# Second-unit weights behind a border are requested without waiting for quarter B12

## The chip, the cores and the metric

The kernel runs on all 8 cores of one Trainium2 chip. Each core computes its own share (half of one of the four sequences) and no core waits for another. The metric is the device time of the slowest core in microseconds (us).

## The reference, cut to what matters

One block of a network: x is normalised, goes through a phase memory with a two-matrix head, and beside it through a gated feed-forward net; all are added.

```python
xn = _layernorm(x)                                   # x: (4, 4096, 1024) f32
# feed-forward branch
h = silu(xn @ w1.T * s1) * (xn @ w2.T * s2)          # 1024 -> 4096
h = gelu(h @ h1.T * h1s)                             # 4096 -> 4096   stage h1
h = gelu(h @ h2.T * h2s)                             # 4096 -> 4096   stage h2
ffn = h @ w3.T * s3                                  # 4096 -> 1024   stage w3
# memory branch
magnitude = sigmoid(xn @ W_mag.T + b_mag) * 5
... cumulative sums over the sequence, phases, context (4096 wide), layer norm of it ...
a = gelu(hn @ W1.T + b1)                             # 4096 -> 2048   stage w1
attn = xn + a @ W2.T + b2                            # 2048 -> 1024   stage w2
return x + attn + ffn
```

## The kernel before, in words

A core has 2048 tokens, in two tiles t = 0 and 1 of 1024. The stages run in this order: fw0, proj0, sig0, sig1, h1-0, h2-0, w3-0, fw1, proj1, h1-1, h2-1, w3-1, w1-0, w2-0, w1-1, w2-1. The ten stages h1, h2, w3, w1, w2 (twice each) are the bulk of it, and each is a product with Strassen's scheme in Winograd's form: the weights of a stage are cut into output units (16 for h1 and h2, 8 for w1, 4 for w3 and w2), a unit has four weight blocks A11, A21, A22, A12, and seven products m1 to m7 take the place of eight. A product is 16 matmuls of 128x512 (8 in w2), all at line 1055.

**The moving side.** The activations of a stage are four quarters B11, B12, B21, B22 in the buffer `ta`, and four sums of them, T1 to T4, which VectorE (DVE) forms at line 1701. All four sums are needed for unit 0: m5 uses T1 = (B12 or its sum) - B11, m6 uses T2, m7 uses T3, m4 uses T4. T2 is formed from T1, T3 replaces B12, T4 is formed from T2. The results of a stage do not fit beside its inputs, so they are spilled to HBM (`spill_d`, or `ctxt_d` for w1) and read back at the border to the next stage by ScalarE's DMA queue, in two parts p = 0 and 1 of each quarter (line 1274, `ta<-spill_d`, 896 KB each between h1, h2 and w3; `ta<-ctxt_d`, 1024 KB each ahead of w1; 384 KB each ahead of w2). Only the last two output units of a stage stay in the buffer and need no transfer.

**When a quarter is read back.** Its slot in `ta` must be free: B11 behind m1 of the last unit, B22 behind m6, B12 behind m5, B21 behind m2.

**The order of products.** In a middle unit u: m1(u), m6(u), m4(u-1), m5(u), m3(u-1), m2(u), m7(u). In the last unit: m1, m6, m4(u-1), m5, m7, m3(u-1), m2, m4, m3. In unit 0: m1, m5, m6, m2, m7. Unit 1 begins with m1(1), m6(1).

**The weights.** They are in HBM as f32 and are converted to bf16 by the DMA. GpSimd (POOL) requests them at line 883 (`wr<-h_t`, `wr<-w_t`, 512 KB written, 1 MB read) in the order A11, A21, A22, A12, into a ring of 12 slots that also holds the sums S1 and S2 of a unit. `left` is the wait until the slot's last user is done. For unit 1 behind a border these users are in the last unit of the stage before: A11 waits for m5, A21 for m7, A22 for m3(u-1), A12 for m2.

**VectorE at a border.** Its instructions are in a fixed order: the last results of the old unit, both parts of T1 (the second waits for B12 part 1), c21 and c12 (lines 1824, 1832), T1's rest, T2, T3, then of the new stage s3 of unit 0 (line 1774), u2 (line 1788), T4, s4 (line 1780), and s1 and s2 of unit 1 (lines 1764, 1769). m6 of unit 1 needs s2 of unit 1.

**What the change touches.** POOL's loop over the stages. In it `landed_b(gpsimd, s, "B12", 1)` is POOL's wait until part 1 of quarter B12 is in the buffer; it stands ahead of unit 1 in each stage whose source is not fw. These are eight: h2, w3, w1 and w2 of both tiles.

Of the kernel before, what the change touches and what calls it, by code (L numbers as in the profile page):

```python
# [47 lines left out]
SRC = {"h1": "fw", "h2": "spill", "w3": "spill", "w1": "ctx", "w2": "spill"}  # L48
# [133 lines left out]
for _s in STAGES:  # L182
    kind, t = _s
# [110 lines left out]
def build_program():  # L294
# [85 lines left out]
    def ap(tensor, off, dims):  # L380
        return bass.AP(tensor, off, [list(d) for d in dims])
# [11 lines left out]
    def ring_all(item, n=2048):  # L393
        return WR[:, PLACE[item] * 2048:PLACE[item] * 2048 + n]
# [147 lines left out]
    def landed_b(engine, s, quarter, p):  # L542

        if EARLY[s] and p == 0:
            engine.wait_ge(ld_e[quarter], 16)
        else:
            engine.wait_ge(ld_b[quarter][p], 16 * (LT_N[s] - (1 if p == 0 and LT_N[s] > LT_EARLY else 0)))
# [4 lines left out]
    def left(engine, item):  # L552

        was = BEFORE[item]
        if was is None:
            return
        kind = was[0]
        if kind == "A11":
            engine.wait_ge(p_m["m1"], was[1] + 1)
            engine.wait_ge(v_s3, was[1] + 1)  # L560
        elif kind == "A12":
            engine.wait_ge(p_m["m2"], was[1] + 1)
            engine.wait_ge(v_s4, was[1] + 1)
        elif kind == "A21":
            engine.wait_ge(p_m["m7"], was[1] + 1)
        elif kind == "A22":
            engine.wait_ge(p_m["m4"], was[1] + 1)
        elif kind == "S1":
            engine.wait_ge(p_m["m5"], was[1] + 1)
        elif kind == "S2":  # L570
            engine.wait_ge(p_m["m3"], was[1] + 1)
        elif kind == "FW":
            _k, (_f, t), j, h = was
            engine.wait_ge(p_fw2, 64 * t + FW_ITEM_END[t, j, h] + 1)
        elif kind == "WP":
            if was[1][1] == 0 and was[2] >= 4:
                engine.wait_ge(p_fill, FILL0["sig", 1] + 4 * (was[2] - 3))
            else:
                engine.wait_ge(p_fill, FILL0[was[1]] + 4 * (was[2] + 1))
        elif was[1][0] == "fw":  # L580
            engine.wait_ge(p_fill, FILL0["proj", was[1][1]] + 32)
            if was[1][1] == 0:
                engine.wait_ge(st_xn, 16)
        else:
            engine.wait_ge(p_fill, FILL0[was[1]] + 16)
# [293 lines left out]
    @block.gpsimd  # L879
    def _(gpsimd):  # L880
        def load(item, src, row, n=2048):
            left(gpsimd, item)
            gpsimd.dma_start(out=ring_all(item, n), in_=ap(src, row * 128 * n, [[n, 128], [1, n]])  # L883
                             ).then_inc(ld_w[PLACE[item]], 16)

        def load_xn(s, i, src):
            item = ("XN", s, i)
            left(gpsimd, item)
            gpsimd.dma_start(out=ap(WR, PLACE[item] * 2048, [[WRP, 128], [TT, 2], [1, TT]]),
                             in_=ap(src, (s[1] * 8 + 2 * i) * 128 * TT, [[TT, 128], [128 * TT, 2], [1, TT]])  # L890
                             ).then_inc(ld_w[PLACE[item]], 16)

        gpsimd.wait_ge(ld_x[1], 16)
        for s in STAGES:
            kind, t = s
            if kind == "fw":
                if t:
                    gpsimd.wait_ge(st_xn, 16 * 5)
                    for i in range(4):
                        load_xn(s, i, xn_d)  # L900
                seen = []
                for j, h, _t in FW_ORDER[t]:
                    if (j, h) not in seen:
                        seen.append((j, h))
                        load(("FW", s, j, h), fw_d, j + 16 * h)
                        if t and len(seen) == 1:
                            for i in range(NRING):
                                gpsimd.wait_ge(ld_r[i], 16 * len(range(i, 16, NRING)))
            elif kind == "sig":
                gpsimd.wait_ge(st_xp, 16 * 4 * (t + 1))  # L910
                for i in range(4):
                    load_xn(s, i, xp_d)
            elif kind == "proj":
                for i in range(8):
                    load(("WP", s, i), wq_d if i < 4 else wmag_d, i % 4)
            else:
                n = 128 * N_K[kind]
                for o in range(N_OUT[kind]):
                    u = U0[s] + o
                    if o == 1 and SRC[kind] != "fw":  # L920
                        landed_b(gpsimd, s, "B12", 1)
                    for part, quad in (("A11", 0), ("A21", 2), ("A22", 3), ("A12", 1)):
                        load((part, u), wt_d[kind], 4 * o + quad, n)

# [1078 lines left out]
```

## Time and profile before

| | |
|---|---|
| median of three runs | 3263.69 us (3024.59, 3263.69, 3469.43) |
| profiled execution, its own time | 3029.28 us |
| its span on the slowest core (core 7) | 3027.7 us |
| spans of the eight cores | 2992.1 to 3027.7 us |
| TensorE (PE) busy | 2921.8 us, 97% of the span |
| VectorE busy | 1797.9 us, 59% |
| mean granted TensorE clock, core 7 | 0.989 |

The profile is of one execution, on its slowest core. A busy time is the union of an engine's instructions. An idle time is put down to what ended it. DMA queue q0 is POOL's (the weights), q10 is ScalarE's (the quarters), q1 is SyncE's (everything else). A DMA queue's share is the time of its packets over the time of 16 DMA engines.

### The profile page before, as it was taken

To read this page: it belongs to the slowest core of one execution; us is meant where nothing else is said; L and a number is where in the kernel's file an instruction comes from. 1 tells how busy PE (TensorE), PEld (TensorE's weight loads), DVE (VectorE), ACT (ScalarE), POOL (GpSimd) and SP (SyncE) were. 2 spreads that over 40 slices of the span, in tenths; PEclk is the share of its full clock that TensorE was granted. 3 is DMA by queue.
4 is the path that set the end of the run, shared out by engine and by line. 5 is a ranking of instruction groups with operands and counts; after the bars stand their busy time and mean duration, and the time that the engine had idled before them with its cause. 6 is when DMAs were issued, how large, how long until landed. Compare 5 with 4: busy or idle time off the path is not lost.

```text
span 3027.7 us, 40426 instructions; the slowest of 8 cores (2992.1 to 3027.7 us)
## 1 busy us (share of the span) xinstructions
PE 2921.8 (97%) x13504; PEld 1323.4 (44%) x13504; DVE 1797.9 (59%) x2573; ACT 910.3 (30%) x1220; POOL 254.6 (8%) x480
## 2 busy tenths in 40 slices
PE   8899999999999999989999999999999999998999
PEld 3354444444444444434444444444444444443444
DVE  7465055776776776854544777767645556347336
ACT  3364432112234341233433334423333202110110
POOL 1000000000000000100000000000000000001000
PEclk9999999999999999989999999999999999999999
DMA  9678588887977779867877777786679989869855
GB/s 217 143 150 193 145 157 186 173 167 136 204 156 147 151 149 207 209 120 160 180 163 145 146 147 149 150 198 149 126 162 202 240 197 218 178 153 213 178 108 122
DMA packets 234889, 506.62 MB, mean 167 GB/s; under 512 B 17216, under 2 KB 114624, under 8 KB 230592
## 3 DMA queue, kind: packets, MB, share of 16 engines
q0 software_dynamic: 68544, 241.20, 50.4%
q1 hardware_dynamic: 156928, 210.40, 22.1%
q10 hardware_dynamic: 9216, 52.43, 5.5%
q8 instruction: 114, 1.87, 0.2%
q14 instruction: 87, 0.71, 0.1%
HBM read 616.17 MB, written 122.68 MB: 244 GB/s over the span
## 4 chain that ended last, share of the span: by engine, by line
PE 76%; DMA 10%; DVE 7%; issue 3%; ACT 2%; SPq 1%; ACTq 0%; DVEq 0%; POOL 0%; POOLq 0%
PE ps L1055 60%; PE ps L986 9%; PE ps L1012 5%; DMA ta<-spill_d 2%; DVE ta L1701 2%; DMA spill_d<-stg 2%; DMA res_d<-att 1%; DMA wr<-w_t 1%; DMA ta<-ctxt_d 1%; ACT att L1239 1%; DMA att<-trig_d 1%; DMA att<-ctx_d 1%; DVE att L1640 1%; DVE att L1637 1%; ACT sc L1254 1%
## 5 line engine op out<-in xcount | busy, mean ns | idle before, releaser
L1055 PE MATMUL ps<-ta,wr 128*128 128x512 bf16 x10304 | 2244.0, 380 | 45.2 <-DVE ta L1701 15.8
L1055 PEld LDWEIGHTS ps<-ta,wr 128*128 128x128 bf16 x10304 | 1006.8, 98 | 1275.9 <-issue 75.9
L986 PE MATMUL ps<-wr 128*128 128x512 bf16 x2048 | 455.4, 384 | 28.4 <-DVE ta L1680 26.0
L986 PEld LDWEIGHTS ps<-wr 128*128 128x128 bf16 x2048 | 201.6, 99 | 279.5 <-issue 49.3
L1320 ACT ACTIVATE stg<-ps,cst 128x512 bf16<-128x512 f32 x168 | 114.6, 687 | 534.7 <-DVE ps L1824 279.3
L883 POOL DMA_DIRECT2D wr<-h_t x256 | 135.5, 530 | 1452.2 <-PE ps L1055 1215.9
L1788 DVE TENSOR_TENSOR sc<-ps,sc 128x512 f32<-128x512 f32 x96 | 66.3, 690 | 280.1 <-PE ps L1055 255.6
L1680 DVE SCALAR_TENSOR_TENSOR ta<-ps,cst,sc 128x512 bf16<-128x512 f32 x128 | 92.5, 748 | 191.8 <-ACT sc L1254 118.1
L1310 ACT ACTIVATE sc<-ps 128x512 f32<-128x512 f32 x96 | 56.8, 591 | 446.6 <-PE ps L1055 446.6
L1832 DVE TENSOR_TENSOR ps<-ps,sc 128x512 f32<-128x512 f32 x96 | 66.9, 697 | 205.6 <-PE ps L1055 205.4
L1012 PE MATMUL ps<-wr 128*128 128x512 bf16 x768 | 166.1, 379 | 2.4 <-DVE ta L1680 2.4
L1764 DVE TENSOR_TENSOR wr<-wr 128x2048 bf16<-128x2048 bf16 (+1 forms) x96 | 112.5, 1172 | 77.8 <-DMA wr<-h_t 69.3
L1701 DVE TENSOR_TENSOR ta<-ta 128x3584 bf16<-128x3584 bf16 (+3 forms) x88 | 128.8, 1511 | 41.8 <-DMA ta<-spill_d 28.3
L1795 DVE TENSOR_TENSOR sc<-ps,sc 128x512 f32<-128x512 f32 x96 | 66.0, 687 | 124.8 <-PE ps L1055 122.0
L1824 DVE TENSOR_TENSOR ps<-ps,sc 128x512 f32<-128x512 f32 x96 | 67.0, 698 | 116.2 <-PE ps L1055 116.2
L1239 ACT ACTIVATE att<-att,cst 128x512 bf16<-128x512 bf16 x128 | 93.7, 802 | 105.7 <-DVE att L1640 105.7
L883 POOL DMA_DIRECT2D wr<-w_t x128 | 67.7, 531 | 686.0 <-PE ps L1055 411.1
L1769 DVE TENSOR_TENSOR wr<-wr 128x2048 bf16<-128x2048 bf16 (+1 forms) x96 | 113.4, 1181 | 16.0 <-PE ps L1012 5.7
L1012 PEld LDWEIGHTS ps<-wr 128*128 128x128 bf16 x768 | 75.0, 98 | 93.4 <-issue 3.3
L1774 DVE TENSOR_TENSOR wr<-wr 128x2048 bf16<-128x2048 bf16 (+1 forms) x96 | 112.7, 1174 | 0.0
L1780 DVE TENSOR_TENSOR wr<-wr 128x2048 bf16<-128x2048 bf16 (+1 forms) x96 | 112.4, 1171 | 0.0
L1254 ACT ACTIVATE sc<-ps,cst 128x512 f32<-128x512 f32 x128 | 82.7, 678 | 95.9 <-PE ps L986 95.7
(149 smaller groups left out, 1735.8 us busy)
## 6 DMA issues: line engine op xcount, KB each, us to landing
wr<-h_t POOLq DMA_DIRECT2D x256, 512.0 KB, 8.9
wr<-w_t POOLq DMA_DIRECT2D x96, 512.0 KB, 9.0
spill_d<-stg SPq DMA_DIRECT2D x68, 512.0 KB, 11.8
wr<-fw_t POOLq DMA_DIRECT2D x64, 512.0 KB, 7.9
ta<-spill_d ACTq DMA_DIRECT2D x32, 896.0 KB, 13.5
ctx_d<-att SPq DMA_DIRECT2D x32, 512.0 KB, 8.6
att<-ctx_d SPq DMA_DIRECT2D x32, 512.0 KB, 11.8
ctxt_d<-att SPq DMA_DIRECT2D x32, 512.0 KB, 7.9
```

The lines of the kernel that those rows point to most:

```text
L883: gpsimd.dma_start(out=ring_all(item, n), in_=ap(src, row * 128 * n, [[n, 128], [1, n]])).then_inc(ld_w[PLACE[item]], 16)
L986: ins = tensor.matmul(psum[2 * q + which][:, 0:C], ring_w(item, 8 * which + k), xn_mov(s, k, half), start=(k == 0), stop=(k == 7))
L1012: ins = tensor.matmul(psum[(f0 + i) % 6][:, 0:C], ring_w(item, (m % 2) * 8 + k), xn_mov(s, k, half), start=(k == 0), stop=(k == 7))
L1055: ins = tensor.matmul(psum[bank][:, 0:C], ring_w(item, k), ta(slot, k), start=(start and i == 0), stop=(i == nk - 1), skip_group_check=not ...
L1239: ins = scalar.activation(out=ab(n_t(j, slot)), in_=ATTB[:, 2 * n_raw(j) + src:2 * n_raw(j) + src + C], func=AF.Identity, scale=vec("lng", ...
L1254: scalar.activation(out=sc(i % 4), in_=psum[2 * (i % 3)][:, 0:C], func=AF.Silu, scale=vec("s1", j + 16 * h)).then_inc(a_silu, 1)
L1320: scalar.activation(out=out, in_=in_, func=AF.Gelu, scale=vec("h1s" if name == "h1" else "h2s", row)).then_inc(ev, 1)
L1701: vector.tensor_tensor(out=out, in0=x, in1=y, op=ALU.subtract).then_inc(v_t[what], 1)
L1764: vector.tensor_tensor(out=ring_all(("S1", u), w), in0=ring_all(a21, w), in1=ring_all(a22, w), op=ALU.add).then_inc(v_s1, 1)
L1769: vector.tensor_tensor(out=ring_all(("S2", u), w), in0=ring_all(("S1", u), w), in1=ring_all(a11, w), op=ALU.subtract).then_inc(v_s2, 1)
L1774: vector.tensor_tensor(out=ring_all(a21, w), in0=ring_all(a11, w), in1=ring_all(a21, w), op=ALU.subtract).then_inc(v_s3, 1)
L1780: vector.tensor_tensor(out=ring_all(("S2", u), w), in0=ring_all(a12, w), in1=ring_all(("S2", u), w), op=ALU.subtract).then_inc(v_s4, 1)
```

## The change

Two lines of POOL's loop are taken out. Nothing else differs, and no engine's order of instructions does.

```diff
@@ -917,8 +917,6 @@
                 n = 128 * N_K[kind]
                 for o in range(N_OUT[kind]):
                     u = U0[s] + o
-                    if o == 1 and SRC[kind] != "fw":
-                        landed_b(gpsimd, s, "B12", 1)
                     for part, quad in (("A11", 0), ("A21", 2), ("A22", 3), ("A12", 1)):
                         load((part, u), wt_d[kind], 4 * o + quad, n)
```

POOL's queue at the border from h1-0 to h2-0, before (-) and now (+). The first two rows are the last weights of unit 0, the others those of unit 1; `p_m5` and the like are the products that free the slot, `ld_B12_1` is part 1 of quarter B12.

```order
 L883 DMA wr<-h_t 128x2048 [waits p_m2,v_s4]
 L883 DMA wr<-h_t 128x2048 [waits p_m7]
-L883 DMA wr<-h_t 128x2048 [waits ld_B12_1,p_m5]
+L883 DMA wr<-h_t 128x2048 [waits p_m5]
 L883 DMA wr<-h_t 128x2048 [waits p_m7]
 L883 DMA wr<-h_t 128x2048 [waits p_m3]
```

The order is the same; one of two waits of A11 is gone, and with it what held A21, A22 and A12 behind it. The same stands at the other seven borders, with the smaller blocks ahead of w2:

```order
 L883 DMA wr<-w_t 128x1024 [waits p_m2,v_s4]
 L883 DMA wr<-w_t 128x1024 [waits p_m7]
-L883 DMA wr<-w_t 128x1024 [waits ld_B12_1,p_m5]
+L883 DMA wr<-w_t 128x1024 [waits p_m5]
 L883 DMA wr<-w_t 128x1024 [waits p_m7]
 L883 DMA wr<-w_t 128x1024 [waits p_m3]
```

Here too only the wait on the quarter has gone.

## Rows read from the trace of the kernel before

**Rows 1.** The page: TensorE's busy time; the group of line 1055 with its idle time.
```profile
PE 2921.8 (97%) x13504; PEld 1323.4 (44%) x13504; DVE 1797.9 (59%) x2573; ACT 910.3 (30%) x1220; POOL 254.6 (8%) x480
...
L1055 PE MATMUL ps<-ta,wr 128*128 128x512 bf16 x10304 | 2244.0, 380 | 45.2 <-DVE ta L1701 15.8
```

**Rows 2.** Chain that ended last, in order of time: start us, us, what.
```profile
768.07 14.61 DMA ta<-spill_d
...
1187.25 11.38 DMA wr<-w_t
...
2386.50 20.89 DMA ta<-spill_d
...
2431.39 58.88 PE ps L1055 x272
...
2490.75 19.60 DMA ta<-ctxt_d
2511.46 14.24 DMA wr<-w_t
```

**Rows 3.** Timelines of POOL, first and sixth border: start, us, what, [idle before <-releaser].
```profile
754.30 0.53 POOL L883 DMA_DIRECT2D wr<-h_t  x1 [2.86 <-PE ps L1055]
783.27 2.12 POOL L883 DMA_DIRECT2D wr<-h_t  x4 [28.43 <-DMA ta<-spill_d]
...
2697.64 1.68 POOL L883 DMA_DIRECT2D wr<-w_t  x3 [19.04 <-DMA ta<-spill_d]
```

**Rows 4.** Timeline of DVE, first border, 755 to 815 us.
```profile
782.77 2.02 DVE L1701 TENSOR_TENSOR ta<-ta 128x3584 bf16<-128x3584 bf16 x1 [0.93 <-DMA ta<-spill_d]
...
786.89 9.84 DVE L1701 TENSOR_TENSOR ta<-ta 128x1024 bf16<-128x1024 bf16 x7 [0.89 <-ACT ta L1320]
...
805.30 1.22 DVE L1769 TENSOR_TENSOR wr<-wr 128x2048 bf16<-128x2048 bf16 x1
```

**Rows 5.** Timelines of PE, first and fifth border.
```profile
806.67 20.88 PE L1055 MATMUL ps<-ta,wr 128*128 128x512 bf16 x96 [0.90 <-DVE wr L1769]
...
2527.57 52.62 PE L1055 MATMUL ps<-ta,wr 128*128 128x512 bf16 x237 [4.30 <-DVE sc L1788]
```

**Rows 6.** DMA of 770.4 to 782.7 us: queue, packets, MB, share of 16 engines.
```profile
q10 hardware_dynamic: 563, 3.58, 100.6%
```

**Rows 7.** DMA of 784 to 800 us, the four weight blocks of unit 1.
```profile
q0 software_dynamic: 587, 2.14, 89.5%
```

**Rows 8.** DMA of 2409 to 2424 us, the same at the fourth border.
```profile
q0 software_dynamic: 576, 2.10, 76.0%
```

**Rows 9.** DMA of 2761 to 2771 us, where three queues have work at once.
```profile
q0 software_dynamic: 176, 0.64, 44.7%
q10 hardware_dynamic: 182, 1.36, 43.5%
q1 hardware_dynamic: 185, 0.35, 10.2%
```

**Rows 10.** DMA of 2772 to 2779.5 us, behind the weights of w1-1's unit 0.
```profile
q10 hardware_dynamic: 276, 2.00, 81.0%
```

**Rows 11.** Timeline of DVE, seventh border (to w1-1), 2750 to 2800 us.
```profile
2779.56 6.89 DVE L1701 TENSOR_TENSOR ta<-ta 128x4096 bf16<-128x4096 bf16 x3 [7.10 <-DMA ta<-ctxt_d]
...
2795.49 1.23 DVE L1764 TENSOR_TENSOR wr<-wr 128x2048 bf16<-128x2048 bf16 x1 [0.90 <-DMA wr<-w_t]
```

**Rows 12.** Timeline of DVE, fifth border, 2505 to 2545 us.
```profile
2510.44 11.29 DVE L1701 TENSOR_TENSOR ta<-ta 128x4096 bf16<-128x4096 bf16 x5 [0.18 <-DMA ta<-ctxt_d]
```

**Rows 13.** Timeline of DVE, sixth border (to w2-0), 2690 to 2722 us.
```profile
2700.36 1.82 DVE L1701 TENSOR_TENSOR ta<-ta 128x1536 bf16<-128x1536 bf16 x2
2705.26 0.70 DVE L1824 TENSOR_TENSOR ps<-ps,sc 128x512 f32<-128x512 f32 x1 [3.08 <-PE ps L1055]
```

**Rows 14.** Busy time by stretch: PE, PEld, DVE, ACT, POOL, then granted clock, DMA share, GB/s.
```profile
1180.00:1200.00 20.00, 16.89 (x77) 7.06 (x75) 14.80 (x11) 1.77 (x3) 2.12 (x4) 1.00 1.01 247
...
2740.00:2760.00 20.00, 15.22 (x57) 6.19 (x58) 15.79 (x18) 0.60 (x1) 2.11 (x4) 0.83 0.61 130
```

## The prediction

> **What bounds the kernel now.** I read the page first: TensorE is busy for 97% of the span, and its 10304 products of line 1055 have only 45.2 us of idle time ahead of them [rows 1]. So no more than 45.2 us can be won by feeding them better, and anything that makes TensorE wait is a loss in full. Next I read the chain of waits at the borders, since the change acts there alone. At the first border (h1-0 to h2-0) the chain follows the transfer of B12 until 782.68 (768.07 + 14.61); at the fourth (h2-1 to w3-1) it follows it until 2407.39 [rows 2]. TensorE's m6 of unit 1 starts at 806.67 [rows 5] and at 2431.39 [rows 2]. Both are 24.0 us behind the landing. The second and third border have the same 24.0. A distance that is equal to a tenth of a microsecond four times is one engine's fixed list of work, and the timeline of VectorE shows it: from 782.77 on it forms T1's second part, T2, T3, T4 and the sums of weights with 0.89 us of idle time, up to line 1769 at 805.30 [rows 4], and TensorE then waits 0.90 us for just that [rows 5].
>
> The reader is to see two things. The landing of B12 sets the pace of each of these borders, through 24 us of VectorE work without slack. And the weights of unit 1 are not late: VectorE takes them up (lines 1764, 1769) with no wait on a DMA.
>
> **What the change adds and moves.** It removes POOL's wait and adds no instruction. POOL idled 28.43 us there and then issued four blocks at once, at 783.27, right behind B12's landing [rows 3]; all four slots were free by then. Now A11 is issued when m5 of the last unit ends, which is when B12's transfer starts (768.07, rows 2), and A21, A22 and A12 follow as m7, m3 and m2 end, about one product apart (3.5 us: 16 of the 272 matmuls that take 58.88 us, rows 2). So 4 MB of f32 reads move from behind B12's transfer to beside it. The question is only what that does to B12.
>
> *Is there room beside it?* No. From 770.4 to the landing at 782.7, queue q10 alone fills 100.6% of the 16 DMA engines [rows 6]. (I let the weights' packets start at 770.4, 2.4 us behind the request; that delay is my choice, and a microsecond more or less changes the border by as much at most.)
>
> *How much work comes between?* The four blocks take 89.5% of 16 us, 14.3 us, at the first border [rows 7] and 76.0% of 15 us, 11.4 us, at the fourth [rows 8]. I take 12.5 us, between the two.
>
> *How is it shared?* The trace shows the case once, at the seventh border, where the weights of w1-1's unit 0 meet the quarters: q0 44.7%, q10 43.5%, q1 10.2% [rows 9]. So beside q0 the quarters get about half. At the first border q10 has 12.3 us of work left at 770.4 (12.3 us at a share of 1.0). At half speed this takes 24.6 us, in which q0 gets 12.3 us done, nearly all its 12.5. B12 lands 12.3 us later, near 795. At borders 2 to 4 q10 has more work left (B12's transfer there takes 18.5 to 20.9 us, as 2386.50 with 20.89 in rows 2), so all four blocks get ahead: 12.5 us each. **Bounds of one border:** below, 0, if q0 got only what q10 leaves; above, 14.3, since q0 has no more than that to put ahead. I take 12.5 because rows 9 are the nearest.
>
> The Trainium skill (DMA: Bandwidth & Descriptors, Queues, rings and completion order) says that each DMA engine goes round between the queues that have work, a packet from each in turn. Rows 9 agree: two queues of long packets get 44.7% and 43.5%. By that rule alone, without rows 9, the sum would be the same, since either way q0's work is used up before B12 lands.
>
> *Does it reach TensorE?* At borders 1 to 4 in full, by the 24.0 us above: 4 x 12.5 = 50 us.
>
> *Border 5* (w3-1 to w1-0): B12 lands at 2510.35 [rows 2], VectorE works on from 2510.44 [rows 12], and TensorE waits 4.30 us for line 1788 until 2527.57 [rows 5]. SyncE's queue shares here too (B12 takes 19.60 us), so the 12.5 us stretch by q1's tenth: 14 us.
>
> *Border 7* (w2-0 to w1-1, half-size products ahead of it): weights are in flight anyway until 2772; from there to 2779.5 q10 has 81.0% of the engines, 6.1 us of work [rows 10]. With the new blocks behind the old ones it gets 43.5%: 14.0 instead of 7.5 us, 6.5 us later. VectorE waited 7.10 us for it already [rows 11]. The 0.90 us that line 1764 waits for a weight are won back [rows 11]. Net 5.5 us.
>
> *Borders 6 and 8* (to w2): blocks of half the size; POOL's wait ended at 2697.64 [rows 3]; T1 starts at 2700.36 without a wait for B12, and VectorE is idle for 3.08 us behind it [rows 13]. A delay of one or two us is covered: 0. If the cover were gone it would be 1 to 2 us each.
>
> *The clock.* Between 1180 and 1200, where TensorE is busy 16.89 of 20 us, the granted clock stays at 1.00 (2.4 GHz); between 2740 and 2760, with 15.22 busy, it is 0.83, part of the time at 1.2 GHz, which costs 17% of 20 us, 3.4 us [rows 14]. Waits of 12 us at five borders can bring such dips, but most of what follows them waits for VectorE anyway. I take 0 and put 10 us into the upper end.
>
> **Sum:** 50 + 14 + 5.5 = 69.5 us. Against the profiled execution's own 3029.3 us: 3098.8, rounded to 3098. That execution lies near the lowest of the three runs (3024.59); their median, 3263.69, is another matter, and I predict the time that stands beside the profiled one.
>
> **Rivals.**
>
> *A, hidden or small.* The quarters lose little: q10 has many packets queued ahead of q0's, or the two queues overlap in the engines better than their shares add up. For it: nothing shows shares of 7 KB packets against the weights before 783. Against: rows 9, and a share of 1.0 that leaves nothing over. If q0 got a quarter of the engines while both have work, each of the first four borders would lose a third of q10's 12.3 us, 4.1, and up to 5.5 at the later ones: about 28 us in all, 3057.
>
> *B, faster.* The chain lists transfers of weights behind the border, 11.38 us at 1187.25 and 14.24 us at 2511.46 [rows 2]. If these were true waits, advancing the blocks would give up to 25.6 us: 3004. The Trainium skill (DMA: Bandwidth & Descriptors, Rules for kernel authors) advises to issue a DMA early and to wait for it late. By it the change is the right one, and the sum would be this rival's. Against: in both places VectorE is working while the transfer lasts (from 2510.44 for 11.29 us, rows 12), so the chain names a wait of its sequencer that ran ahead; the true waits on unit 1's weights are 0.90 us [rows 11]. It decides for faster only if B12 is delayed by under a microsecond.
>
> *C, worse.* The waits bring a dip of 3.4 us at each of six borders, uncovered, and each block costs 14.3: 5 x 14.3 + 2 + 6.5 + 20 = 100 us, 3129.
>
> *D, nothing happens.* Slots that are not free in time would make the removed wait idle. Rows 3 exclude it: four blocks at once.
>
> **Chances.** Forecast 0.74, A 0.17, B 0.03, C 0.06. A measurement of this kernel can tell about 2% from no change, 60.6 us. My sum is 69.5, so a part of the forecast itself lies within it: with 10.5 us per border instead of 12.5 the sum is 59. I give slower 0.64, the same 0.34, faster 0.02. Range: from 3045 (most of A outside) to 3120.
>
> **What would show it.** POOL's idle time behind the transfer of B12 (28.43 us at the first border, rows 3) gone, and the blocks issued one by one, 3.5 us apart. B12's transfer of 27 instead of 14.6 us at the first border, 31 to 33 at the next three. The 24.0 us from its landing to m6 of unit 1 unchanged. TensorE's idle time at line 1055 up from 45 to about 115 us, named after line 1701. Queues q0 and q10 both near half for some 24 us. I would be wrong if B12's transfer kept its length (rival A), if the 24.0 us shrank (VectorE's list had slack), or if the delay came from B11 or B22 instead.

## The result and the profile after

The changed kernel is slower: ratio 1.0212, 95% interval 1.0168 to 1.0256, from executions of 3085.88 and 3087.24 us against 3020.45 and 3024.59 us of the kernel before. Whether it is slower by more than 2% stays open, as the interval reaches to both sides of 2%. The medians over all four executions of each, 3135.3 and 3144.14 us, contain executions in which a die ran at a lower clock (up to 3469.43 us, and the profiled one with 3183.35 us), so they do not tell what the change did. The rows below are therefore of the changed kernel in a second series (ratio 1.0202, interval 1.0172 to 1.0231). Lines above the diff keep their numbers, those behind it are two lower: 1053 for 1055, 1699 for 1701.

The page and the groups of lines, which answer to [rows 1]:

```profile
PE 2932.6 (95%) x13504; PEld 1324.7 (43%) x13504; DVE 1798.0 (58%) x2573; ACT 911.8 (30%) x1220; POOL 254.5 (8%) x480
...
L1053 PE MATMUL ps<-ta,wr 128*128 128x512 bf16 x10304 | 2257.4, 381 | 95.6 <-DVE ta L1699 68.8
```

TensorE's idle time at the products went from 45.2 to 95.6 us, 50.4 more, and the busy time of the same products from 2244.0 to 2257.4, 13.4 more. Together 63.8 us; the span grew from 3027.7 to 3088.9, by 61.2.

The chain that ended last, in order of time, which answers to [rows 2]. Of the kernel before it has three more transfers of B12, at the second, third and seventh border:

```profile
1165.61 20.53 DMA ta<-spill_d
...
1989.23 18.45 DMA ta<-spill_d
...
2763.64 15.82 DMA ta<-ctxt_d
```

and of the changed kernel:

```profile
766.60 29.87 DMA ta<-spill_d
...
820.48 20.88 PE ps L1053 x96
...
1179.41 33.47 DMA ta<-spill_d
...
1236.89 45.05 PE ps L1053 x208
...
2013.78 31.81 DMA ta<-spill_d
...
2069.59 20.88 PE ps L1053 x96
...
2424.81 33.26 DMA ta<-spill_d
...
2482.07 58.88 PE ps L1053 x272
...
2541.43 31.20 DMA ta<-ctxt_d
...
2823.76 17.66 DMA ta<-ctxt_d
```

B12's transfer takes 29.87 us at the first border (14.61 before), and 33.26 at the fourth (20.89). Add start and duration, and subtract from the start of m6 of unit 1: 820.48 - 796.47 = 24.0, 1236.89 - 1212.88 = 24.0, 2069.59 - 2045.59 = 24.0, 2482.07 - 2458.07 = 24.0. The transfer grew and what follows did not. At the fifth border TensorE waits for line 1786 (1788 before) until 2589.06, 16.4 us behind B12's landing, where it was 17.2 us before.

POOL's timeline at the first border, which answers to [rows 3]: the four blocks of unit 1, no longer at once.

```profile
766.65 0.53 POOL L883 DMA_DIRECT2D wr<-h_t  x1 [13.29 <-PE ps L1053]
770.10 0.53 POOL L883 DMA_DIRECT2D wr<-h_t  x1 [2.93 <-PE ps L1053]
773.56 0.53 POOL L883 DMA_DIRECT2D wr<-h_t  x1 [2.92 <-PE ps L1053]
777.07 0.53 POOL L883 DMA_DIRECT2D wr<-h_t  x1 [2.99 <-PE ps L1053]
```

DMA queues between 769 and 795 us (packets, MB, share of the 16 engines), which answers to [rows 6], where q10 had the engines alone:

```profile
q10 hardware_dynamic: 697, 4.43, 55.5%
q0 software_dynamic: 563, 2.07, 47.7%
```

In these 26 us q0 gets 12.4 us of engine time, which is nearly the whole of its four blocks (563 of the 576 packets in [rows 8]). All of it is ahead of B12's end at 796.47.

VectorE's timeline at that border, which answers to [rows 4], and TensorE's, which answers to [rows 5]:

```profile
790.30 2.03 DVE L1699 TENSOR_TENSOR ta<-ta 128x3584 bf16<-128x3584 bf16 x1 [14.03 <-DMA ta<-spill_d]
796.57 2.03 DVE L1699 TENSOR_TENSOR ta<-ta 128x3584 bf16<-128x3584 bf16 x1 [4.25 <-DMA ta<-spill_d]
...
819.10 1.23 DVE L1767 TENSOR_TENSOR wr<-wr 128x2048 bf16<-128x2048 bf16 x1
```

```profile
792.47 3.08 PE L1053 MATMUL ps<-ta,wr 128*128 128x512 bf16 x7 [5.64 <-DVE ta L1699]
798.74 3.78 PE L1053 MATMUL ps<-ta,wr 128*128 128x512 bf16 x9 [3.20 <-DVE ta L1699]
...
820.48 4.69 PE L1053 MATMUL ps<-ta,wr 128*128 128x512 bf16 x21 [0.90 <-DVE wr L1767]
```

VectorE waits 14.03 and 4.25 us for the two parts of B12 (0.93 us for the second one before, rows 4), TensorE waits behind it at m5 of unit 0, and the last wait, 0.90 us for the sum of weights, is what it was.

Busy time by stretch (PE, PEld, DVE, ACT, POOL, then clock, DMA share, GB/s), the first and the fourth border:

```profile
780.00:800.00 20.00, 11.16 (x43) 4.24 (x42) 5.26 (x4) 0.70 (x2) 0.00 (x0) 0.88 0.96 252
...
2445.00:2465.00 20.00, 5.33 (x16) 1.82 (x16) 7.87 (x6) 1.77 (x3) 0.00 (x0) 0.66 0.78 236
```

Each stretch is 20 us long. At the fourth border TensorE is busy for 5.33 us of it, and the granted clock is 0.66 of full speed in the mean, so part of the stretch ran at the lower level, 1.2 GHz. Since m6 of unit 1 keeps its 24.0 us, the slower products fill the wait for VectorE and do not come on top of it there. I put the 13.4 us of added busy time down to such stretches; they were not counted product by product.

### The profile page after: what moved, and what is told of

The parts are those of the page before. It is cut to its first block, busy times and chain, and to the rows that moved or that the text cites. A ratio compares the mean times of both kernels' runs of the same rounds, so it can differ in the third digit from the quotient of the medians.

```text
span 3181.7 us, 40418 instructions; the slowest of 8 cores (3118.6 to 3181.7 us)
## 1 busy us (share of the span) xinstructions
PE 3049.8 (96%) x13504; PEld 1353.8 (43%) x13504; DVE 1800.4 (57%) x2573; ACT 913.0 (29%) x1220; POOL 254.5 (8%) x480
## 4 chain that ended last, share of the span: by engine, by line
PE 80%; DMA 8%; DVE 6%; issue 3%; ACT 2%; ACTq 0%; DVEq 0%; SPq 0%; POOLq 0%
PE ps L1053 61%; PE ps L984 12%; PE ps L1010 6%; DMA ta<-spill_d 4%; DVE ta L1699 2%; DMA ta<-ctxt_d 2%; ACT att L1237 1%; DMA spill_d<-stg 1%; ACT sc L1252 1%; DVE att L1638 0%; DVE ta L1678 0%; PE ps L935 0%; DVE att L1635 0%; PE ps L937 0%; DMA att<-x_fm 0%
## 5 line engine op out<-in xcount | busy, mean ns | idle before, releaser
L1053 PE MATMUL ps<-ta,wr 128*128 128x512 bf16 x10304 | 2298.5, 386 | 82.9 <-DVE ta L1699 58.7
L1053 PEld LDWEIGHTS ps<-ta,wr 128*128 128x128 bf16 x10304 | 1019.0, 99 | 1355.8 <-issue 264.2
L984 PE MATMUL ps<-wr 128*128 128x512 bf16 x2048 | 502.6, 413 | 15.7 <-DVE ta L1678 13.5
L984 PEld LDWEIGHTS ps<-wr 128*128 128x128 bf16 x2048 | 212.8, 104 | 301.6 <-issue 189.0
L1010 PE MATMUL ps<-wr 128*128 128x512 bf16 x768 | 190.0, 417 | 2.4 <-DVE ta L1678 2.4
L1010 PEld LDWEIGHTS ps<-wr 128*128 128x128 bf16 x768 | 80.6, 105 | 111.8 <-issue 81.8
L1767 DVE TENSOR_TENSOR wr<-wr 128x2048 bf16<-128x2048 bf16 (+1 forms) x96 | 113.4, 1181 | 16.0 <-PE ps L1010 5.8
```

Source lines behind the costliest of these rows:

```text
L984: ins = tensor.matmul(psum[2 * q + which][:, 0:C], ring_w(item, 8 * which + k), xn_mov(s, k, half), start=(k == 0), stop=(k == 7))
L1010: ins = tensor.matmul(psum[(f0 + i) % 6][:, 0:C], ring_w(item, (m % 2) * 8 + k), xn_mov(s, k, half), start=(k == 0), stop=(k == 7))
L1053: ins = tensor.matmul(psum[bank][:, 0:C], ring_w(item, k), ta(slot, k), start=(start and i == 0), stop=(i == nk - 1), skip_group_check=not ...
L1767: vector.tensor_tensor(out=ring_all(("S2", u), w), in0=ring_all(("S1", u), w), in1=ring_all(a11, w), op=ALU.subtract).then_inc(v_s2, 1)
```

## The experiments

### How many blocks are early

The wait is put behind the first K blocks of unit 1 instead of ahead of all.

```diff
-                    if o == 1 and SRC[kind] != "fw":
-                        landed_b(gpsimd, s, "B12", 1)
-                    for part, quad in (("A11", 0), ("A21", 2), ("A22", 3), ("A12", 1)):
+                    for i, (part, quad) in enumerate((("A11", 0), ("A21", 2), ("A22", 3), ("A12", 1))):
+                        if i == K and o == 1 and SRC[kind] != "fw":
+                            landed_b(gpsimd, s, "B12", 1)
                         load((part, u), wt_d[kind], 4 * o + quad, n)
```

K = 1:

> POOL's wait for B12 stands behind A11 of unit 1 instead of ahead of it: one block of four is requested early, at all eight borders. Sharing theory (B12's transfer is lengthened by the weights that get ahead of it, and the rest of the border follows it at 24.0 us): the full change lengthened B12's transfer by 11 us for four blocks at borders 3 to 5, so one block gives 2.8 us each; 5 borders make 14 us, ratio 1.004 to 1.006. B12's transfer at the third border 21.2 us (18.45 before, 29.53 with four blocks). Rival (any meeting of the two queues at the border costs most of the delay, whatever its size, for instance through the loss of an undisturbed stream or through the clock): 8 us or more each, ratio 1.012 or more.

K = 2:

> The wait stands behind A11 and A21 of unit 1: two blocks of four are early. Sharing theory: 5.5 us for each of borders 1 to 5, 28 us in all, ratio 1.008 to 1.011; B12's transfer at the third border 24.0 us. Rival (a fixed price for the meeting): the same as with one block or with four.

The change itself (K = 4):

> The changed kernel once more, to have a profile beside the others on one chip. Sharing theory: ratio 1.019 to 1.023; B12's transfer 11 us longer than before at borders 1 to 5, 3 us at border 7, nothing at 6 and 8; distance from its landing to m6 of unit 1 still 24.0 us; TensorE's idle time at the products line up by 40 to 65 us, and the rest of some 64 us from stretches at the lower clock. Clock theory (most of the loss comes from dips of the granted clock, not from waits): idle time up by less than 25 us.

The chain at the third border, with one block early:

```profile
1994.53 20.91 DMA ta<-spill_d
...
2039.44 20.88 PE ps L1055 x96
```

and with two:

```profile
2000.65 25.32 DMA ta<-spill_d
...
2049.95 20.88 PE ps L1055 x96
```

| blocks early | B12's transfer, third border | the five large borders, sum | per block and border | ratio (95%) | us, from the ratio |
|---|---|---|---|---|---|
| 0 (before) | 18.45 | 94.1 | | 1 | |
| 1 | 20.91 | 109.5 | 3.1 | 1.0059 (1.0040 to 1.0079) | 18 |
| 2 | 25.32 | 127.7 | 3.4 | 1.0119 (1.0083 to 1.0155) | 36 |
| 4 (the change) | 31.81 | 159.6 | 3.3 | 1.0202 (1.0172 to 1.0231) | 61 |

(The sums are those of the chain's five transfers, each on the slowest core of its run: 18.15, 23.77, 20.91, 23.89 and 22.81 us with one block early, 21.43, 27.58, 25.32, 27.24 and 26.09 with two. The last column is the ratio's part over one times 3027.) The price is proportional to the work that gets ahead: 3.1 to 3.4 us for each block, and the time follows the sum of the transfers to within 5 us. The slowest core is another one in each run (7, 1, 5 and 3), and the cores differ. Over all eight cores, B12's transfer at borders 1 to 4 grew by 3.4, 3.3 and 3.0 us per block in the mean, so the slope does not hang on the choice of the core.

A fixed price for the meeting of two queues falls, and so does the clock as the cause: the idle time rose by 50 us, not by less than 25. In size the expectations were somewhat low: with two blocks the ratio is above the 1.011 that I gave as the upper end, and the full change lengthened B12's transfer by 11.6 to 15.3 us, not by 11.

### The other side: a longer wait

```diff
-                        landed_b(gpsimd, s, "B12", 1)
+                        landed_b(gpsimd, s, "B21", 1)
```

> The kernel before with one name changed: POOL waits for part 1 of B21, which lands some 4 to 6 us behind B12. B12 is not touched by it. Theory: since the list of VectorE has 15 us from B12's landing to T4, and the weights of unit 1 are not used until 21 us behind it, neither side waits: ratio 0.999 to 1.002, the 24.0 us unchanged. Rival (the wait also had a price on the weights' side, so that its removal is partly a gain): VectorE waits for weights at line 1764, the 24.0 us grow, ratio 1.005 or more.

No ratio is on record for it. Its two lowest executions took 3032.53 and 3038.29 us, the 17 lowest of the kernel before beside them 3025.07 to 3047.66, all but one below 3038: no difference can be read from these. The group of line 1055:

```profile
L1055 PE MATMUL ps<-ta,wr 128*128 128x512 bf16 x10304 | 2246.6, 380 | 45.1 <-DVE wr L1769 13.8 <-DVE sc L1788 9.9 <-DVE ta L1701 9.7
```

The idle time is unchanged (45.2 before), but its first name is now line 1769, the sum of weights, with 13.8 us instead of 7.9. Where does it come from? TensorE's waits for that line in the kernel before, here, and in the changed kernel (us in total, times, longest):

```profile
PE ps L1055 <- DVE wr L1769: 7.9, 7, 3.1
```

```profile
PE ps L1055 <- DVE wr L1769: 13.8, 9, 6.4
```

```profile
PE ps L1053 <- DVE wr L1767: 4.8, 6, 0.9
```

At the first four borders the wait is at most 0.90 us in all three, so there the theory held: neither side waits. The longest wait is in w2-0, one unit behind unit 1: 3.11 us in the kernel before, 6.40 with the later hold, none with the hold removed. A second one, 2.28 us, is new in w1-1. So the rival was right at the small borders alone: there a later hold makes the weights late, and the kernel before already paid some 3 us in w2-0 for its hold, which the change won back.

### The three small borders alone

```diff
-                    if o == 1 and SRC[kind] != "fw":
+                    if o == 1 and SRC[kind] != "fw" and s not in (("w2", 0), ("w1", 1), ("w2", 1)):
```

> The wait is removed at borders 6, 7 and 8 alone (w2-0, w1-1, w2-1) and stays at the five large ones. Theory: borders 6 and 8 cost nothing, border 7 costs 2 to 3 us (B12's transfer of 15.8 us becomes 18 to 19), ratio 1.000 to 1.002. The prediction's 5.5 us for border 7 would give 1.002. If these borders gained from earlier weights (the 3.11 us and 0.90 us that TensorE and VectorE wait for weights there), the ratio would be 0.998 or less.

Ratio 1.0009, interval 0.9996 to 1.0021: about 3 us, at most 6, and no gain that can be measured. In the changed kernel, B12's transfer at border 7 takes 17.66 us (chain above) where it took 15.82, but these are two different cores. On cores 0 to 3 of this run (granted clock 0.988 to 0.992) it takes 15.91 to 19.27 us, where the same cores of the kernel before took 12.10 to 14.72: 4.3 us more in the mean. The 3 us won back in w2-0 stand against it. The five large borders carry the loss.

### B12 ahead of B22

ScalarE's requests are reordered; POOL's wait stays. The wait for m6 is kept, since c22 writes into B22's slot.

```diff
             load_parts(s, "B11")
-            load_parts(s, "B22")
+            scalar.wait_ge(p_m["m6"], u + 1)
             c22(o - 1)
             hook(s, o, 0)
             load_parts(s, "B12")
+            load_parts(s, "B22")
...
                 if o == n - 1 and reload:
                     load_parts(s, "B11")
-                    load_parts(s, "B22")
                 hook(s, o, 0)
                 if o == n - 1 and reload:
                     load_parts(s, "B12")
+                    load_parts(s, "B22")
```

> The kernel before, with its wait, but ScalarE requests B22 behind B12 instead of ahead of it (the wait for m6 stays, so no slot is written early). T1 needs B11 and B12 alone. If B12's landing paces the border, it now lands 5.7 us earlier, and the list of VectorE starts up to 5 us earlier where it waited (borders 2 to 4), where m3 of the last unit allows it: 2 to 5 us each, 6 to 15 us in all, ratio 0.995 to 0.998. B12's transfer at the third border 12 to 14 us. If instead the sum of all quarters paces the border (B22 is late in its place), the ratio is 1.000 and the distance from B12's landing to m6 of unit 1 grows from 24.0 to 29 us.

Ratio 0.9987, interval 0.9972 to 1.0001: smaller than expected. TensorE's timeline at the second border shows where gain was lost, and the fourth has such a wait of 4.76 us:

```profile
1166.49 29.30 PE L1055 MATMUL ps<-ta,wr 128*128 128x512 bf16 x132
1198.47 31.89 PE L1055 MATMUL ps<-ta,wr 128*128 128x512 bf16 x144 [2.68 <-DMA ta<-spill_d]
```

At the second border the waits for VectorE's sums are gone, and TensorE waits for B21, requested at 1177.18 and landed at 1198.33. B12's earlier landing releases POOL's weights earlier, at 1180.03, and these now meet the later quarters: between 1181 and 1198 q0 has 57.3% of the engines and q10 44.6%. It is the mechanism of the change again, one quarter further on. At the third border TensorE has no such wait, so the loss is not the same everywhere.

### The same order with the wait taken away, or moved to B21

> The changed kernel (no wait for B12) with B12 requested ahead of B22. Theory: fewer of the quarters' packets stand ahead of B12, so less of the weights' work gets ahead of it: B12's transfer at the third border 20 to 23 us instead of 31.8; but B22 and B21 are as late as in the changed kernel, so TensorE waits for them instead, ratio 1.012 to 1.018. If only B12's landing mattered, the ratio would be 1.005 or less.

Ratio 1.0115, interval 1.0083 to 1.0147: 35 us instead of 61, just below the range that was expected. B12 is requested at 2001.73 at the third border, and VectorE begins T1's second part at 2025.81, so its transfer takes some 24 us, instead of 31.8 in the changed kernel (20 to 23 were expected). The chain now names a later quarter, and m6 of unit 1 follows it by 17.2 us, since less of VectorE's list hangs on it:

```profile
2005.43 31.38 DMA ta<-spill_d
...
2054.03 20.88 PE ps L1053 x96
```

So with no wait at all the order of the requests saves 26 us, and T1 is formed while the later quarters still come in.

> B12 is requested ahead of B22 as in the last experiment, and POOL waits for part 1 of B21, the last quarter, instead of B12. There the first quarter's gain went into TensorE's waits for the last quarters (2.68 us at the second border, 4.76 us at the fourth, ended by a transfer into ta), while the weights of unit 1, released earlier, shared the engines with them. Theory: whatever quarter is last to be used must not meet the weights; the four quarters land 3 to 5 us earlier, TensorE's wait for a transfer into ta falls to under 2 us a border, ratio 0.994 to 0.998. Rival (the weights of unit 1 now come too late): VectorE waits for a weight at lines 1764 or 1780, TensorE for line 1769, ratio 1.000 or more.

Ratio 0.9987, interval 0.9969 to 1.0004. The interval reaches into the ranges of both, the theory (up to 0.998) and the rival (from 1.000). The waits are the rival's: they changed sides. TensorE's and VectorE's waits:

```profile
PE ps L1055 <- DVE wr L1770: 27.1, 9, 6.0
```

```profile
DVE wr L1765 <- DMA wr<-w_t: 24.4, 5, 7.8
```

With B12 first, the hold until B21 is too late at large borders too: TensorE waits 5.17 us for line 1770 at the second and at the fifth.

### Between the two: wait for B22

With B12 first, B22 lands between B12 and B21. The last of the two kernels also lets A12, which is used last, wait for B21.

```diff
-                    if o == 1 and SRC[kind] != "fw":
-                        landed_b(gpsimd, s, "B12", 1)
                     for part, quad in (("A11", 0), ("A21", 2), ("A22", 3), ("A12", 1)):
+                        if o == 1 and SRC[kind] != "fw" and part in ("A11", "A12"):
+                            landed_b(gpsimd, s, "B22" if part == "A11" else "B21", 1)
```

> B12 requested ahead of B22; POOL waits for part 1 of B22, which lands between B12 and B21. Waiting for B12 left the last quarter meeting all four blocks (TensorE waited for a transfer into ta), waiting for B21 made the weights late (24.4 us of VectorE's waits at line 1765). Theory of a balance: B21 (5.7 us of work) meets the weights alone and lands 5.7 us late at most, the weights start 5.7 us earlier than behind B21; both waits shrink, ratio 0.995 to 0.998. Rival (the sum of all work of the border, quarters and weights, is what paces it once B12 is first): the same 0.998 to 1.000 as both neighbours, the wait only moves.

> As the last, but A12 of unit 1 waits for B21 part 1, while A11, A21 and A22 wait for B22 part 1: three blocks meet B21 instead of four, and A12 is used last (line 1780 of unit 1). Theory of a balance: 0 to 2 us a run better than with one wait for B22. Rival: no difference that can be measured, ratio within 0.001 of the last.

Ratios 0.9947 (0.9930 to 0.9965) and 0.9944 (0.9925 to 0.9964): both beat the kernel before, by 16 us, and cannot be told from each other. The group of line 1055 with one wait for B22:

```profile
L1055 PE MATMUL ps<-ta,wr 128*128 128x512 bf16 x10304 | 2242.4, 380 | 30.7 <-DVE wr L1770 9.9 <-DVE sc L1789 9.2 <-DVE sc L1796 7.5
```

The idle time is 30.7 us (45.2 before), and no part of it over 10 us has one name. Of line 1770's 9.9 us, 3.04 are the wait in w2-0 that the kernel before has too. A hold until B22 with the old order of the quarters was not run, so what each of the two edits is worth here is not told apart.

## Why the prediction was right or wrong

**The mechanism held.** POOL's idle time behind B12 is gone and its four blocks come 3.5 us apart. q0 and q10 share the engines nearly in halves, 47.7% and 55.5%, and nearly all of q0's work lies ahead of B12's end. The Trainium skill's rule of a packet from each queue in turn (DMA: Bandwidth & Descriptors, Queues, rings and completion order) agrees with these two shares. They do not tell it from a rule of equal times, since a packet takes about as long in either queue (0.35 and 0.33 us, from the shares and the 563 and 697 packets). The 24.0 us from B12's landing to m6 of unit 1 stayed 24.0 at all four borders.

**The size held in sum, less so by term.** Forecast +69.5 us; the span grew by 61.2, and the two ratios say 64 and 61 of some 3025. By term (the third column compares the slowest cores, 7 before and 3 after; the fourth is a mean over cores, at borders 1 to 4 over all eight, from the request to VectorE's start on B12's second part, at 5 and 7 over the six to eight whose chain has the transfer):

| term | forecast | growth of B12's transfer | the same, mean of cores |
|---|---|---|---|
| borders 1 to 4 | 4 x 12.5 = 50 | 15.3 + 12.9 + 13.4 + 12.4 = 54.0 | 48 |
| border 5 | 14 | 11.6 | 10.5 |
| border 7 | 5.5 | 1.8 | 3.7 |
| border 6 | 0 | not measured; TensorE's 3.11 us in w2-0 are gone | |
| borders 6 to 8 together | 5.5 | in time at most 6 (ratio 1.0009, up to 1.0021) | |

The first border went past the bound of 14.3 that I gave for one border, by 1.0 us on the slowest cores; over all eight it grew by 10.8.

Three terms were mis-sized. Border 5: I stretched the 12.5 us by a tenth for SyncE's queue, as if q1 had work for as long as the transfer lasts. It moved 652 packets (1.20 MB) in 2492 to 2510 before, and 646 (1.19 MB) in 2543 to 2572 after: the same work, so nothing was to be added; measured 11.6. Border 7: I let the new blocks queue behind the old ones and share with the quarters from 2772 to B12's landing, 6.5 us, less 0.9. The transfer grew by 1.8 us on the slowest cores and by 3.7 in the mean, so the forecast is too high, but by how much is not well known, and why was not tested. Border 6: the 0 left out that the hold made TensorE wait 3.11 us in w2-0, which the change won back.

**The time as a number missed.** The range 3045 to 3120 holds 3085.88 and 3087.24, the executions that compare with the profiled one of before. It does not hold 3135.3, the median over all four executions, nor the 3183.35 of the execution that was profiled. The step that failed is the one at the sum: "I predict the time that stands beside the profiled one". The sum was set on 3029.3, and no term stood for executions such as the two longer ones before (3263.69 and 3469.43); what came were two such among four, 3183.35 and 3414.88. Only the difference between two kernels was predicted by my argument, and not which executions a median would fall on.

**"Slower" against "the same".** I gave slower by over 2% a chance of 0.64. The ratio is 1.0212 with an interval that reaches from 1.0168, and 1.0202 in the second series: slower beyond doubt, and at the edge of 2%, as a sum only 9 us above that bound allowed. Neither "over 2%" nor "within 2%" is shown.

**The clock.** I took 0 for it. TensorE's products were busy 13.4 us longer, and the clock was low inside the waits; the idle time rose by 50 instead of the 70 us that I named as the sign, and the two together make the loss. As a price 0 was right at the first four borders; as a description of the trace it was incomplete.

**Rivals.** A (hidden or small) falls by the shares. B (faster): the chain's rows `DMA wr<-w_t` were no waits. The wait on unit 1's weights was 0.90 us; what I had not counted are the 3.11 us one unit further in w2-0, so B had some 3 us of truth against 60. The Trainium skill's advice to issue a DMA early and to wait for it late (DMA: Bandwidth & Descriptors, Rules for kernel authors) did not pay here: the engines had no time over at these borders (q10 alone had 100.6% of them, rows 6), and the ratio is 1.0212. C (worse, 3129 us, a ratio of 1.033) is excluded by the interval. The removed wait was doing work: it kept some 12 us of transfers that nobody needed yet out of the way of one on which 24 us of VectorE's work hang.

## What to carry to other kernels

A wait that holds back a request may be what puts one DMA queue's transfer ahead of another's, as it did here: before it is removed, look at the DMA share of the stretch, and if it is full, charge the moved work to the transfer that the path follows. Measure the distance from that transfer's landing to the next wait of the busiest engine: where it is the same at every border, a delay passes through in full. And where transfers compete, order them by who needs them first and try the border's hold at each landing in turn; here, with the order changed, the hold at B22 was better (0.9947) than at B12 or at B21 (0.9987 each).

## What the runs showed that I had not expected

The price was linear within 0.3 us: 3.1, 3.4 and 3.3 us per 512 KB block (1 MB read), the same as a block's own engine time (11.4 to 14.3 us for four, rows 7 and 8). Reordering the quarters alone gave almost nothing (0.9987), and with the hold moved to B21 as well no more (0.9987); the new order with the hold until B22 gave 0.9947. The small borders had a price of the hold itself, 3 us in w2-0, that runs against the large ones. And TensorE, busy for 5.33 of the 20 us from 2445 to 2465, ran at 0.66 of full speed in the mean without costing time, as VectorE was the slower one until m6 of unit 1.
